# A graph convolution with a selected feed-forward part: own products ahead of neighbours, the passage reordered, the last turn stored by blocks

### What is the reference?

```python
def conv(x, edge_index, W_l, b, W_r):          # agg: mean of the source rows of each target
    return agg @ W_l + b + x @ W_r
h = relu(conv(layernorm(x), edges, W1_l, b1, W1_r))
x = x + conv(h, edges, W2_l, b2, W2_r)
xn = layernorm(x)
weights = xn @ wr + br
sel_idx = top_k(weights, n // 2)[: n // 2 - 1]
y = gelu(xn[sel_idx] @ w1 + b1) @ w2 + b2      # 256 -> 1024 -> 256
x = x + xn;  x[sel_idx] += y * weights[sel_idx]
```

### Which lines change?

Three places change. At the start of stage B, TensorE does transposes and own dense products (bias and `W2_r`) of groups 0 and 1 before the neighbours of either; their products with `W2_l` follow afterwards, those of group 0 before and those of group 1 behind the inputs of group 2. At the passage from B to C, SyncE stores the first statistics before its last two turns of loads and GpSimd waits for the stores of rows instead; VectorE does the router's rows ahead of `head_total` and `head_rows`; `next_eight(2)` moves into turn 1 of C; TensorE transposes the first selected rows ahead of the dense products of the last group; ScalarE and VectorE run the remaining rows of B in another order among the first turn of C. In the last turn of C each block of 125 rows has a PSUM bank, a semaphore and a store of its own.

```diff
@@ -119,6 +119,7 @@
         ASK_BANK = (None, 0, 5, 6)
+        LAST_BANKS = (6, 7, 4, 5)
         SG = sb("SG", [R, 2, TN, 4])
@@ -171,7 +172,7 @@
         c = sems("c_", "step counted total cand octs over8 over rest_in stat_out max8 tab8 idx sidx g0 g1 sc0 sc1 "
-                       "x2 T hiT loT h1 gelu hlo bb tied m2a m2b y")
+                       "x2 T hiT loT h1 gelu hlo bb tied m2a m2b y m2k yk")
         ctx.enter_context(nc.allow_non_contiguous_dma(reason="a few columns of the set-up"))
@@ -341,16 +342,13 @@
                     load_xb(2 * i + s - 1, 1 - s, False)
+            sp.wait_ge(b["tab"], HEAD_GROUPS)
+            sp.wait_ge(c["stat_out"], 16)
+            store_stats(0, HEAD_COLS, c["stat_out"])
             for g in range(NG - 4, NG - 2):
...
                 load_xb(g - 1, (g - 1) % 2, False)
-
-            sp.wait_ge(b["tab"], HEAD_GROUPS)
-            for s in range(2):
-                sp.wait_ge(b[f"st{s}"], 32 * (HEAD_GROUPS // 2))
-            sp.wait_ge(c["stat_out"], 16)
-            store_stats(0, HEAD_COLS, c["stat_out"])
             for g in range(NG - 2, NG + 3):
@@ -522,6 +520,8 @@
             pool.wait_ge(c["stat_out"], 32)
+            for s in range(2):
+                pool.wait_ge(b[f"st{s}"], 32 * (HEAD_GROUPS // 2))
             for n in range(3):
@@ -550,8 +550,16 @@
                 store_selected(2 * i + 1, 1)
-            for n in range(3):
-                store_selected(2 * pairs + n, n % 2)
+            for n in range(2):
+                store_selected(2 * pairs + n, n)
+            pool.wait_ge(c["sc0"], 16 * TN * (pairs + 1))
+            gp.tensor_copy(isc[:, 0, :], n_tab[:, ds(TN * (2 * pairs + 2), TN)]).then_inc(c["sidx"], 1)
+            wait_apart(c["sidx"], 2 * pairs + 3)
+            for k in range(TN):
+                pool.wait_ge(c["yk"], k + 1)
+                gp.indirect_dma_start(out=out, out_offset=bass.IndirectOffsetOnAxis(ap=isc[:, 0, k:k + 1], axis=0),
+                                      in_=YO[:, 0, k, :], in_offset=None,
+                                      bounds_check=N - 1, oob_is_err=False).then_inc(c["sc0"], 16)
             for s in range(2):
@@ -705,12 +713,12 @@
-            def low_parts(g, s, e, blocks):
+            def low_parts(g, s, e, blocks, behind=0):
...
                     hi, lo = (XTH, XTL) if own else (ATH, ATL)
-                    dve.wait_ge(e["hi"], 2 * KD * g + n + 1)
+                    dve.wait_ge(e["hi"], 2 * KD * g + n + 1 + behind)
                     v.tensor_tensor(lo[:, s, d, :], banks[bank][:, 0:GN], hi[:, s, d, :].bitcast(fp32),
@@ -921,7 +929,7 @@
-            def router_b(g, s, ends=True):
+            def rstd_b(g, s):
@@ -929,6 +937,10 @@
                                        ALU.mult, ALU.mult).then_inc(b["nmr"], 1)
+
+            def router_b(g, s, ends=True):
+
+                rstd_b(g, s)
                 dots(s).then_inc(b["dot"], 1)
@@ -946,19 +958,23 @@
                 low_parts(g, s, b, range(KD, 2 * KD))
-                if between is not None:
-                    between()
                 if first:
...
                     router_b(g - 2, s, not last)
+                if between is not None:
+                    between()
...
             edge_ends(1, 1, b, True)
-            turn_b(0, 0, 0, True)
-            turn_b(1, 1, 0, True)
+            low_parts(0, 0, b, range(KD))
+            low_parts(1, 1, b, range(KD), -KD)
+            low_parts(0, 0, b, range(KD, 2 * KD), KD)
+            edge_ends(2, 0, b, False)
+            low_parts(1, 1, b, range(KD, 2 * KD))
+            edge_ends(3, 1, b, False)
             with dve.Fori(0, NG // 4 - 2) as i:
@@ -1006,10 +1022,8 @@
             turn_b(NG - 2, 0, NG // 2 - 1, False, True)
-            next_eight(2, head_key)
             low_parts(NG - 1, 1, b, range(2 * KD))
             x1_b(NG - 3, 1, NG // 2 - 2)
-            router_b(NG - 3, 1, False)
@@ -1171,6 +1185,15 @@
                 last.then_inc(c["y"], 1)
+
+            def result_last(n, s, turn):
+
+                dve.wait_ge(c["bb"], n + 1)
+                dve.wait_ge(c[f"sc{s}"], 16 * TN * turn)
+                for k in range(TN):
+                    dve.wait_ge(c["m2k"], k + 1)
+                    v.scalar_tensor_tensor(YO[:, s, k, :], banks[LAST_BANKS[k]][0:R, 0:D], w_sel[:, s, k:k + 1], BB[:, s, k, :],
+                                           ALU.mult, ALU.add).then_inc(c["yk"], 1)
@@ -1206,25 +1229,28 @@
                     between(n, 3)
-                result_c(n, s, turn, first, 0)
-                if not last:
+                if search and first:
+                    next_eight(2, head_key)
+                if last:
+                    result_last(n, s, turn)
+                else:
+                    result_c(n, s, turn, first, 0)
                     low_c(n + 1)
-                result_c(n, s, turn, first, 1)
+                    result_c(n, s, turn, first, 1)
             norm_c(0, 0, 0, True)
+            router_b(NG - 3, 1, False)
+            x1_b(NG - 2, 0, NG // 2 - 1)
             low_c(0)
-            x1_b(NG - 2, 0, NG // 2 - 1)
+            router_b(NG - 2, 0, False)
             hidden_c(0, range(2))
-            router_b(NG - 2, 0, False)
             x1_b(NG - 1, 1, NG // 2 - 1)
-            hidden_c(0, range(2, 4))
+            hidden_c(0, range(2, KH))
+            norm_c(1, 1, 0, True)
+            add_c(0, 0, True)
             router_b(NG - 1, 1, False)
-            hidden_c(0, range(4, 6))
-            add_c(0, 0, True)
-            hidden_c(0, range(6, KH))
-            norm_c(1, 1, 0, True)
+            result_c(0, 0, 0, True, 0)
             add_c(1, 1, True)
-            result_c(0, 0, 0, True, 0)
             low_c(1)
@@ -1418,7 +1444,13 @@
             edge_weights(0, 0)
-            for g in range(4):
+            edge_weights(1, 1)
+            high_parts(0, 0, b, True, range(KD))
+            high_parts(1, 1, b, True, range(KD))
+            high_parts(0, 0, b, True, range(KD, 2 * KD))
+            high_parts(1, 1, b, True, range(KD, 2 * KD))
+            edge_weights(2, 0)
+            for g in range(2, 4):
                 turn_b(g, g % 2, g // 2, g)
@@ -1426,7 +1458,8 @@
                 turn_b(g, g % 2, g // 2, 4)
-            turn_b(NG - 1, 1, NG // 2 - 1, 4, True)
+            high_parts(NG - 1, 1, b, False, range(2 * KD))
+            sqrt_b(NG - 3, 1)
@@ -1453,14 +1486,12 @@
             high_c(0, True)
-            hidden_c(0, True, range(2))
+            rows_b(NG - 3, 1, NG // 2 - 2, False)
             sqrt_b(NG - 2, 0)
-            hidden_c(0, True, range(2, 4))
             rows_b(NG - 2, 0, NG // 2 - 1, False)
+            hidden_c(0, True)
             sqrt_b(NG - 1, 1)
-            hidden_c(0, True, range(4, 6))
             rows_b(NG - 1, 1, NG // 2 - 1, False)
-            hidden_c(0, True, range(6, KH))
             high_c(1, False)
@@ -1600,6 +1631,25 @@
+            def own_b(s):
+                for m in range(TN // 2):
+                    t.matmul(banks[4 + 2 * s + m][0:R, :].rearrange("p (n d) -> p n d", n=2), ones_r[:, 0:R],
+                             bias_r[:, :, :].broadcast_to([P, 2, D]), start=True, stop=False)
+                for k in range(TN):
+                    o = banks[4 + 2 * s + k // 2][0:R, (k % 2) * D:(k % 2) * D + D]
+                    for d in range(KD):
+                        at = slice(R * k, R * k + R)
+                        three(o, XTH[:, s, d, at], XTL[:, s, d, at], w_hi["w2r"][:, d, :], w_lo["w2r"][:, d, :], False)
+
+            def edges_b(s, done):
+                for k in range(TN):
+                    o = banks[4 + 2 * s + k // 2][0:R, (k % 2) * D:(k % 2) * D + D]
+                    for d in range(KD):
+                        at = slice(R * k, R * k + R)
+                        last = three(o, ATH[:, s, d, at], ATL[:, s, d, at], w_hi["w2l"][:, d, :], w_lo["w2l"][:, d, :],
+                                     d == KD - 1 and k % 2 == 1)
+                last.then_inc(done, 1)
+
             def repair(f, second):
@@ -1628,10 +1678,23 @@
             repair(fa, False)
-            inputs_b(0, 0, 0, True)
-            for g in range(2):
-                inputs_b(g + 1, (g + 1) % 2, (g + 1) // 2, False)
-                outputs_b(g, g % 2, True)
+            for s in range(2):
+                pe.wait_ge(b[f"h{s}"], 32)
+                if s:
+                    pe.wait_ge(b["lo"], KD)
+                transposes(XN[:, s], b["T"])
+            for s in range(2):
+                pe.wait_ge(b["lo"], KD * (s + 1))
+                own_b(s)
+            for s in range(2):
+                pe.wait_ge(b[f"ga{s}"], 16 * TE)
+                pe.wait_ge(b["Sw"], s + 1)
+                if s:
+                    pe.wait_ge(b["lo"], 3 * KD)
+                neighbours(GB[:, s], s, b["A"])
+            edges_b(0, b["D"])
+            inputs_b(2, 0, 1, False)
+            edges_b(1, b["D"])
             with pe.Fori(1, NG // 2 - 3) as i:
@@ -1640,12 +1703,12 @@
```

(19 more changed lines are left out.)

### Where does the old version spend its time?

How to read it: one execution, slowest core, us unless ns; L and a number is a source line. 1 busy time by engine, 2 the same in 40 slices (tenths; PEclk the granted TensorE clock), 3 DMA queues, 4 the chain that set the end, 5 groups by cost and what they waited for, 6 DMA issues and landing times.

```text
span 3115.8 us, 76806 instructions
## 1 busy us (share of the span) xinstructions
PE 3010.6 (97%) x23436; PEld 2905.3 (93%) x23437; DVE 2341.6 (75%) x7803; ACT 1940.2 (62%) x3933; POOL 2052.9 (66%) x2341
## 2 busy tenths in 40 slices
PE   2999999999998999999999998999999999999998
PEld 2999999999998999999999988898999999989997
DVE  7888888888875999999999987876555555555543
ACT  2988888888884666666666655444544445445443
POOL 5666666666645565656666555777777777777873
PEclk9999999999999999999999999999999999999999
DMA  5777777777766888888888873211222112222220
GB/s 136 189 194 191 194 195 194 195 194 194 192 175 176 239 238 235 241 235 241 232 240 237 238 215 89 51 42 41 48 42 46 41 40 47 43 45 51 45 50 22
DMA packets 471653, 448.14 MB, mean 144 GB/s; under 512 B 172093, under 2 KB 426780, under 8 KB 471574
## 3 DMA queue, kind: packets, MB, share of 16 engines
q1 hardware_dynamic: 341574, 259.34, 29.9%
q0 software_dynamic: 127600, 184.74, 24.8%
q10 hardware_dynamic: 2400, 3.15, 0.3%
HBM read 316.97 MB, written 130.37 MB: 144 GB/s over the span
## 4 chain that ended last, share of the span: by engine, by line
PE 76%; POOL 11%; issue 8%; DVE 2%; DMA 1%; ACT 1%; SPq 1%; POOLq 0%; DVEq 0%; ACTq 0%
PE ps L1514 15%; PE ps L1516 15%; PE ps L1515 15%; PE ps L1528 14%; PE ps L1521 6%; POOL sb_HB L422 4%; PE ps L1668 3%; PE ps L1669 3%; PE ps L1670 3%; POOL sb_SG L422 2%; POOL result L504 2%; POOL rest_rows L511 2%; PE ps L1543 2%; POOL sb_pool_scrap L386 0%; POOL sb_G L422 0%
## 5 line engine op out<-in xcount | busy, mean ns | idle before, releaser
L422 POOL DMA_INDIRECT sb_G<-hidden,sb_idx x500 | 522.8, 1046 | 215.8 <-issue 174.8
L422 POOL DMA_INDIRECT sb_G<-in_x,sb_idx x500 | 523.3, 1047 | 175.4 <-issue 175.1
L714 DVE TENSOR_TENSOR sb_U<-ps,sb_U 128x500 fp32r<-128x500 f32 x800 | 501.7, 670 | 179.9 <-ACT sb_U L1282 179.0
L1282 ACT ACTIVATE sb_U<-ps 128x500 fp32r<-128x500 f32 x800 | 436.3, 587 | 264.3 <-PE ps L1528 200.9
L1528 PE MATMUL ps<-sb_S,sb_G 128*128 128x100 f32 x4000 | 483.2, 277 | 36.2 <-ACT sb_G L1301 21.6
L1528 PEld LDWEIGHTS ps<-sb_S,sb_G 128*128 128x128 f32 x4000 | 470.6, 195 | 37.8 <-issue 20.1
L1161 DVE TENSOR_TENSOR sb_U<-sb_GL,sb_U 128x500 fp32r<-128x500 f32 x408 | 277.5, 682 | 268.6 <-ACT sb_U L1447 266.1
L1514 PE MATMUL ps<-sb_f_hi,sb_U 128*125 128x256 f32 x1632 | 464.5, 285 | 8.0 <-DVE sb_U L1161 7.7
L1515 PE MATMUL ps<-sb_f_lo,sb_U 128*125 128x256 f32 x1632 | 460.0, 282 | 0.0
L1516 PE MATMUL ps<-sb_f_hi,sb_U 128*125 128x256 f32 x1632 | 459.3, 281 | 0.0
L1446 ACT ACTIVATE sb_GL<-ps,sb_fb_col 128x500 f32<-128x500 f32 x408 | 277.4, 680 | 230.8 <-PE ps L1670 185.4
(11 more groups left out here) (303 smaller groups left out, 8719.1 us busy)
## 6 DMA issues: line engine op xcount, KB each, us to landing
sb_X<-in_x SPq DMA_DIRECT2D x200, 448.0 KB
hidden<-sb_O SPq DMA_DIRECT2D x100, 448.0 KB
sb_X<-hidden SPq DMA_DIRECT2D x100, 448.0 KB
result<-sb_O SPq DMA_DIRECT2D x100, 448.0 KB
sb_X<-in_x SPq DMA_DIRECT2D x200, 52.0 KB
sb_edge_tab<-edge_records SPq DMA_DIRECT2D x500, 2.0 KB
sb_G<-in_x,sb_idx POOLq DMA_INDIRECT x500
sb_G<-hidden,sb_idx POOLq DMA_INDIRECT x500
```

Source lines behind the costliest of these rows:

```text
L422: gp.indirect_dma_start(out=out_t[:, j], out_offset=None, in_=table, in_offset=bass.IndirectOffsetOnAxis(ap=offsets[:, j:j + 1], axis=0), ...
L714: v.tensor_tensor(lo[:, s, d, :], banks[bank][:, 0:GN], hi[:, s, d, :].bitcast(fp32), ALU.subtract).then_inc(e["lo"], 1)
L1282: s_.activation((XTH if own else ATH)[:, s, d, :], banks[bank][:, 0:GN], ACT.Copy).then_inc(e["hi"], 1)
```

### How long did it take before?

| what | value |
|---|---|
| time of the profiled execution | 3117.58 us |
| span of its trace | 3115.8 us |
| busy: PE / PEld / DVE / ACT / POOL | 3010.6 / 2905.3 / 2341.6 / 1940.2 / 2052.9 us |
| granted TensorE clock, mean | 0.991 |
| chain that ended last, by engine | PE 76%, POOL 11%, issue 8%, DVE 2%, DMA 1% |
| gathers of hidden rows (L422), 500 of them | busy 522.8 us, 1046 ns each; 215.8 us of GpSimd idle before them |
| PE busy in 945 to 985 us (A to B) | 27.03 of 40 us, clock 0.83 |
| PE busy in 1850 to 1875 us (end of B) | 17.23 of 25 us, clock 0.86 |
| PE busy in 1900 to 1925 us (start of C) | 19.49 of 25 us, clock 0.80 |
| PE busy in 3100 to 3116 us (end) | 3.13 of 16 us, clock 0.69 |
| stage B at its steady pace, 985 to 1003 us | PE 18.00 of 18 us, DVE 16.80, POOL 12.04; DMA share 0.94 |

### What happened to the run time?

Change in run time: -0.55%.

The changed kernel takes 3103.91 us (median of six runs, 3103.27 to 3105.21) against 3120.11 us (3117.27 to 3121.88) for the kernel before, run beside it: a ratio of 0.9945, 95% interval 0.9935 to 0.9955, so 16.2 us less by the medians.

A forecast was written before the change was run, and what follows sets the result against it. TensorE was taken to bound the kernel, hardly waiting inside the stages; savings of 3 + 5.5 + 8.5 + 5.5 = 22.5 us would take it from 3121.4 to about 3099 us, range 3090 to 3109.

The forecast's parts named there:

- the end of the second convolution: Passage from B to C, up to the transposes of the selected rows: they came 11 us late; about half, 5.5 us, should return.
- the start of the feed-forward part: First to next transposes of selected rows in stage C: 32.9 us against about 20 without waits; 8.5 us expected back.
- Router ahead of the head work: Passage from B to C: head work ahead of router's rows holds ScalarE, then TensorE; router first, one selection step fewer: 5.5 us.
- Early statistics: Passage from B to C: statistics leave some 25 us sooner, so their 10.82 us store is no longer waited for.
- The feared crowding of the gathers: End of stage B: the early statistics store crowds gathers and loads of the last groups; part of the case ending at 3124 us.
- Transposes first, fewer table changes: Start of stage C: transposes ahead of the last dense products, two fewer ScalarE table changes; 8.5 us back, one low-part wait stays.
- Last turn by blocks: End of the kernel: stored by blocks, only the last store follows the last result, some 1.5 us behind it; 5.5 us.
- Own products ahead of neighbours: Start of stage B: about 6 us of own products move into an 8.8 us wait; groups 2 and 3 then wait; 3 us gained.
- Nothing for stage C: Stage C behind its first transposes: the sum 3 + 5.5 + 8.5 + 5.5 has no term for it.
- The forecast's way to the other side: Early store crowds last groups, and stage C search turns, bounded by VectorE, take back the gain: 3124 us; slower by over 0.2% 0.02.

### Why the forecast held, and where it was off

The main cause of the outcome is the passage from the second convolution to the feed-forward part. Between the neighbour products of the fourth group from the end and the transposes for the second turn of the feed-forward part, TensorE took 86.19 us before and takes 71.97 us now: 14.2 us of the 15.0 us by which the span shrank. With the reordered passage alone on the kernel before, the kernel took 3106.2 us beside 3121.0 us. The forecast had 5.5 us for the end of the second convolution and 8.5 us for the start of the feed-forward part, 14 us in all. Measured up to the end of the last dense products and from there on, it was 4.5 and 9.7 us: the sum fits better than its parts, and that is partly luck.

**Router ahead of the head work.** Forecast: VectorE's head work, a step of the selection of rows, holds up ScalarE and through it TensorE. That is what happens. ScalarE's in-order stream has the pass over the router's rows ahead of the copies that TensorE needs next, so what VectorE spends on the head first, and what it waits there for TensorE's count, is passed on to TensorE: before, that pass waited 7.70 us for VectorE, now 1.20 us. With the head work put back ahead, the kernel took 3111.1 us, 7.2 us more than the changed one. In its trace the loss up to the transposes of the first selected rows is 7.9 us: 4.0 us were waits, and about 3.8 us matmuls at half pace behind them. Two waits of 2.67 and 3.15 us were each followed by twenty products that took 4.07 and 4.49 us, at a granted clock of 0.56 and 0.51, where they take 2.4 us at 1.00.

**Early statistics.** Forecast: leaving some 25 us sooner, the store is no longer waited for. It left 27 us sooner, and GpSimd began to fetch selected rows right behind its last gather. With the store put back behind the last loads, GpSimd waited 7.88 us for it, and the kernel took 3107.7 us, 3.7 us more. The feared crowding of the gathers did not show: with the store early, the groups around it keep their pace of 9.2 to 9.5 us.

**Transposes first, fewer table changes.** Forecast: together with the early store 8.5 us at the start of the feed-forward part. From the end of the last dense products to the transposes for turn 1 it was 33.0 us before and is 23.3 us now, where the transposes of turn 0 (the first turn) have moved ahead of those products (0.8 us of this). Of the 9.7 us, 5.7 are waits (7.2 before, 1.5 now) and some 3.2 are matmuls at a higher granted clock, 0.93 in this stretch now and 0.84 before; the forecast named waits only. The transposes alone are worth little: put back behind the dense products, the kernel took 3105.3 us, 1.4 us more by the medians and 3.1 us in the trace up to the transposes for turn 1. What is left beside them and the early store would be the other order on ScalarE and VectorE, which lets ScalarE run through the activations of turn 0 without going to and fro between square root and activation; its share was not measured by itself, so this is argued and not shown.

The Trainium skill says, in "ScalarE: Activation LUTs", section "What ACT_TABLE_LOAD costs", that a change of table set costs about 1.28 us for the load and 1.38 us for a drain. This case's trace agrees on the load (1.28 us) and shows no such drain: before, one activation ended at 1902.70 us, the load began at 1902.71, and the next activation began at 1904.01. The forecast counted two changes fewer; there are three, five table loads in the whole trace where there were eight, so 3.9 us of ScalarE's time by the trace. How much of that TensorE had waited for was not measured.

**Last turn by blocks.** Forecast: 5.5 us. From the last matmul to the end it was 12.94 us and is 7.57 us: 5.37 us. The kernel with the passage alone kept 12.93 us. Two kernels that differ by these stores alone took 3101.3 us with them and 3106.2 us without. The old order waited for two results, then copied the indices and issued four stores of 1.5 us each; now indices are there beforehand and one store is left.

**Own products ahead of neighbours: the step that failed.** Forecast: about 6 us of matmuls move into a wait of 8.8 us for gathered rows, and since GpSimd paces the next groups, 3 us of that remain. The matmuls did move. What the step overlooked is that the neighbour products of the first group also free the buffer into which the third gather goes. Behind the own products of both groups they ended at about 967.3 us instead of 962.9, GpSimd idled for 3.54 us, and the gathers behind came that much later. From the first transposes of the second convolution to its fourth group from the end, 1.0 us was lost instead of 3 us won (0.5 to 2.0 us in the four kernels with this order). With the neighbour products of group 0 put between the own products of group 0 and of group 1, the idle time fell to 0.28 us and the same stretch became 2.3 us shorter than before the change, near the forecast; that kernel took 3100.2 us.

**Nothing for stage C: the second step that failed.** The forecast carried the passage's gain to the end undiminished. From the transposes for turn 1 to those for the last turn it took 1148.52 us before and takes 1151.50 us now, and between 1151.5 and 1153.0 us in all six kernels of the experiments, which are the changed kernel with one or two parts put back or moved. 1.2 us of the 3.0 are lost in turns 1 to 9. Turn 1 alone is 1.6 us longer, and not through its waits, which are 1.56 us in both; the profile by stretches shows the mean clock at 0.94 there, where it was 1.00 before. Its columns are the stretch and its length, the busy time (and instructions) of PE, PEld, DVE, ACT and POOL, the granted clock, the share of the DMA engines and GB/s; turns 0, 1 and 4 of the kernel before, and then of the changed one:

```profile
1895.84:1928.58 32.74, 25.68 (x129) 21.78 (x130) 22.97 (x80) 21.51 (x33) 15.98 (x15) 0.84 0.28 66
1928.58:1954.23 25.65, 24.09 (x156) 21.62 (x155) 16.98 (x44) 11.68 (x19) 20.44 (x20) 1.00 0.23 53
2001.71:2029.58 27.87, 25.60 (x160) 23.03 (x159) 23.55 (x73) 10.83 (x18) 16.85 (x18) 0.94 0.17 39
```

```profile
1885.62:1915.97 30.35, 28.81 (x180) 26.30 (x181) 24.91 (x96) 19.65 (x34) 7.83 (x10) 0.94 0.31 79
1915.97:1943.23 27.26, 25.70 (x156) 23.21 (x155) 18.60 (x50) 11.66 (x19) 22.21 (x21) 0.94 0.23 51
1991.25:2018.24 26.99, 24.27 (x161) 21.90 (x160) 23.18 (x71) 10.70 (x18) 16.91 (x17) 1.00 0.17 41
```

The 156 matmuls of turn 1 are busy for 25.70 us at a clock of 0.94 and for 24.09 us at 1.00: that is the 1.6 us. But turn 4 goes the other way: its clock was 0.94 before and is 1.00 now, and it is 0.9 us shorter. And in three of the other kernels turn 1 keeps a clock of 1.00 and still takes 26.8 to 27.2 us, with 2.3 to 2.7 us of waits. So the clock in turn 1 explains this one profile and not the loss. What all seven changed kernels share is that turns 1 to 9 are 1.2 to 3.1 us longer than before, with a wait of 0.3 us for VectorE's low parts in turn 3 that was not there. The forecast's way to the other side, that the search turns take back what was gained, came true to that small extent; what sets it stays open.

The other 1.75 us are lost in turns 31 to 37, where a few turns take 23.4 to 27 us instead of 23.03 in every kernel here, the one before included. In the changed kernel GpSimd waits for another engine for no more than 0.3 us in the 440 us ahead of them (2200 to 2640 us). That GpSimd's queue sets them is read from the chain of waits and was not tested, and there is one profile of the kernel before to hold against seven (1.1 to 1.8 us more from turn 10 on), so this part may be chance.

In sum the forecast of 22.5 us fell short by about 4 us at the start of B and 3 us in stage C; the passage as a whole and the end were right to within half a microsecond.

### What carries over to other kernels?

When work is moved into a wait, ask what the work that it now precedes was releasing: a consumer that reads late frees its buffer late, and the producer behind it may be what sets the pace. Here a gap's filler belonged behind the first instruction that frees a buffer, and not ahead of it. And where an engine runs its stream in order, optional work such as a selection step belongs behind whatever another engine's next input hangs on; two waits of about 3 us were followed here by 3.8 us of lower pace on top of their 5.8 us. What is given back elsewhere belongs in the sum too: the forecast had no term for the turns behind the passage.

### What did the runs show of the hardware?

TensorE's granted clock makes a wait dearer than it looks, and not by its length alone. Behind a wait of 3.15 us twenty products took 4.49 us at a clock of 0.51, in the kernel before as with the head work put back. Behind a wait of 2.67 us at the same place the same products took 2.45 us at 1.00 in the kernel before, and 4.07 us at 0.56 with the head work put back in the changed kernel.

An indirect gather of 128 rows of 1 KB costs GpSimd 1.0 us and 0.3 us to the next, five of them with their index copy 7.3 us (967.38 to 974.65). Memory traffic hardly matters to that in the changed kernel: there a group took 7.27 us where the share of the DMA engines was 0.25 (967.38 to 974.65), and 7.47 us where it was 0.78 (989.43 to 996.90).
